# Attention and top-2 experts on one Trainium2 core: GpSimd's row scatters in another order, some of them behind a wait for the scores

## The chip, the cores and the metric

The kernel runs on one core of one Trainium2 chip. The metric is the device time of a whole launch in microseconds (us); the figure of a kernel is the median of its runs.

## The reference, cut to what matters

There are 16 batches of 256 tokens of 128 numbers. Each batch is normalised, goes through causal attention whose weights are squared scores (16 heads, chunks of 64), and is added back. Then each token is normalised again, a gate picks two of 8 experts, and of the experts' results the one of the later expert counts for the token:

```
A = jnp.einsum('bhcf,bhsf->bhcs', qi, ki) ** 2 * mask
...
o = (inter_o + intra_o) / (inter_z + intra_z + EPS)[..., None]
...
for i in range(n_exp):
    wi = wf[:, i:i + 1]
    h = jax.nn.relu(xf * wi @ w1[i] + b1[i])
    y = h @ w2[i] + b2[i]
    out = jnp.where(wi > 0, y, out)
```

## The kernel before, in words

The work has two stages. The **attention stage** handles a batch in every period of a software pipeline, written out by hand for each engine: `for p in PERIODS`, p from 2 to 14. In period p, TensorE makes the scores of batch p-1 (`core`) in three units, `score(core, 0)`, `(core, 1)`, `(core, 2)`, all into the same PSUM tile `sc`. ScalarE squares each unit into SBUF (`square`, line 499), and only then may TensorE write the next unit into `sc`. GpSimd multiplies the diagonal part of each squared unit by the causal mask (`mask`, line 660). TensorE multiplies the masked units of the batch before (`late`, p-2) by the values (`weigh_first`, `weigh_second`), and VectorE turns and divides the result (`spread`, `divide`, lines 846 to 862). VectorE also does the routing of a pair of batches: its logits (`route_logits`) in even periods, its choice (`route_sum` to `route_rows`) in odd ones, where TensorE makes a prefix sum in between (`prefix`, read at line 959). GpSimd's part is small and fixed in order: in even periods two roots (`norm1_root`, `norm2_root`, lines 665 to 675) beside the masks, and from period 6 on the scatter of a routed batch.

That scatter is two indirect DMAs (`scatter`, line 686), one for each 128 tokens: each writes 128 rows of `rows` to the places in DRAM that `slot_i` names. In period p the batch is p-6 (`send`), and both of its DMAs are issued between `mask(core, 1)` and `mask(core, 2)`. Batches 9, 10 and 11 are sent behind the periods, among the masks of the last two batches, C = 14 and Z = 15. Batches 12 to 15 are sent in the experts' stage.

In the **experts' stage** each of 39 tiles of 128 gathered rows goes through: the row load by SyncE (line 450, which waits once for all scatters of batches 0 to 11, `rows_out[0]`), ScalarE's normalisation (line 603), a transpose on TensorE (line 1258), up, relu, down, and an indirect DMA to the output by GpSimd (line 725).

The engines meet only in semaphores. TensorE's last matmul of a unit adds one to `scored`; ScalarE's `square` waits for it. GpSimd waits for `squared`, which ScalarE counts. TensorE's other signals named below are `v_done` (values made), `av_done` (weighing done), `prefix_done` and `wo_done`. For batch 15 TensorE's queue is

```
score(Z, 0)
project_o(B)
weigh_second(C)
score(Z, 1)
score(Z, 2)
weigh_first(Z)
project_o(C)
weigh_second(Z)
```

and then the transposes of the first two experts' tiles.

Of the kernel before, what the change touches and what calls it, by code (L numbers as in the profile page):

```python
# [13 lines left out]
def attention_moe_kernel(nc, x, Wq, Wk, Wv, Wo, gate_w, gate_b, w1, b1, w2, b2, out):  # L14
# [7 lines left out]
    NB, L, D = x.shape  # L22
    P = 128
    NTK = L // P
    H, F, HD = 16, 16, 8
    E, _, FF = w1.shape
    FC = FF // P
    TOK = NB * L
# [19 lines left out]
    UNITS = [[(0, 0), (0, 3), (0, 2)], [(0, 1), (1, 1)], [(1, 0), (1, 3), (1, 2)]]  # L48
    NU = len(UNITS)
    WIDTH = [sum(MEETS[c][1] - MEETS[c][0] for _, c in unit) for unit in UNITS]  # L50


# [36 lines left out]
    with ctx:  # L89
# [3 lines left out]
        def sem(name):  # L93
            return ctx.enter_context(nc.semaphore(name))
# [194 lines left out]
        scored = sem("scored")  # L289
# [50 lines left out]
        A, B, C, Z = range(NB - 4, NB)  # L340
# [5 lines left out]
        def of(p, lag):  # L346
            return p - lag if 0 <= p - lag < NB else None

        def pair_of(p, lag):

            return (p - lag) // PAIR if 0 <= p - lag < NB and (p - lag) % PAIR == 0 else None
# [18 lines left out]
        def diagonal(b, u):  # L370

            if u == 1:
                return unit(b, u)[:, :, :].rearrange("p c (n t) -> p c n t", n=2)[:, :, :, 0:CH]
            return unit(b, u)[:, :, L - CH:L + 2 * CH].rearrange("p c (n t) -> p c n t", n=3)

        def not_after(own):
            return causal[:, :].unsqueeze(1).unsqueeze(1).broadcast_to(own.shape)
# [261 lines left out]
        def _(pool):  # L639
# [13 lines left out]
            nc.gpsimd.iota(number1_i[:, :], pattern=[[1, E]], base=1, channel_multiplier=0)  # L653
            nc.gpsimd.iota(tile_i[:, :], pattern=[[1, WIDE]], base=0, channel_multiplier=0).then_inc(pool_step, 1)

            def mask(b, u):

                pool.wait_ge(squared, NU * b + u + 1)
                own = diagonal(b, u)
                nc.gpsimd.tensor_tensor(own, own, not_after(own), ALU.mult).then_inc(masked, 1)  # L660

            def norm1_root(b, at):
                n = ln1_count(b)
                pool.wait_ge(ln1_stats, ln1_stats_count(at.stop - 1))
                nc.gpsimd.tensor_scalar_add(ve1[:, at, :], mv1[:, at, :, 1], LN_EPS).then_inc(ln1_var, 1)
                pool.wait_ge(ln1_var, n)
                nc.gpsimd.tensor_tensor(rstd1[:, at, :], ve1[:, at, :], minus_half[:, 0:at.stop - at.start, :],
                                        ALU.pow).then_inc(ln1_rstd, 1)

            def norm2_root(k):  # L670
                pool.wait_ge(ln2_stats, PAIR * k + PAIR)
                nc.gpsimd.tensor_scalar_add(of_pair(ve2, k), of_pair(rows, k)[:, :, :, FACTOR],
                                            LN_EPS).then_inc(ln2_var, 1)
                pool.wait_ge(ln2_var, k + 1)
                nc.gpsimd.tensor_tensor(of_pair(rstd2, k), of_pair(ve2, k), minus_half[:, :, :],
                                        ALU.pow).then_inc(ln2_rstd, 1)

            def scatter(b, parts=range(NTK)):
                pool.wait_ge(slots_ready, b // PAIR + 1)
                if b % PAIR == 0 and 0 in parts:  # L680

                    reach = [min(-(-PT * P * k // (PADDED * P)), REGION // (PADDED * P)) for k in (b // PAIR, b // PAIR + 1)]
                    for i in range(*reach):
                        pool.wait_ge(pads_in[i], 16)
                for j in parts:
                    nc.gpsimd.indirect_dma_start(  # L686
                        out=region, out_offset=bass.IndirectOffsetOnAxis(ap=slot_i[:, b, j:j + 1], axis=0),
                        in_=rows[:, b, j, :], in_offset=None).then_inc(rows_out[b // (PAIR * EARLY)], 16)
# [12 lines left out]
            nc.gpsimd.tensor_copy(tile_no[:, :], tile_i[:, :])  # L701
            pool.wait_ge(causal_made, 1)
            mask(0, 0)
            nc.gpsimd.memset(pad_rows[:, :, :], 0.0)
            nc.gpsimd.iota(rows[:, :, 0, IDCOL].bitcast(i32), pattern=[[L, NB]], base=CH, channel_multiplier=1)
# [5 lines left out]
            pool.wait_ge(pool_step, 6)  # L711
            nc.gpsimd.memset(pad_rows[:, :, IDCOL].bitcast(i32), NOWHERE).then_inc(pool_const, 1)
            mask(0, 1)
            norm1_root(2 * PAIR, slice(2 * PAIR, 3 * PAIR))
            mask(0, 2)

            def early_y(t, e):
# [13 lines left out]
            for p in PERIODS:  # L731
                core, send, logits = of(p, CORE), of(p, SEND), pair_of(p, LOGITS)
                if pair_of(p, -2) is not None and p > PAIR:
                    norm1_root(p + 2, slice(p + 2, p + 2 + PAIR))
                mask(core, 0)
                if logits is not None:
                    norm2_root(logits)
                mask(core, 1)
                if send is not None:
                    scatter(send)  # L740
                mask(core, 2)

            scatter(NB - 7, [0])
            mask(C, 0)
            scatter(NB - 7, [1])
            mask(C, 1)
            scatter(NB - 6, [0])
            mask(C, 2)
            scatter(NB - 6, [1])
            scatter(NB - 5)  # L750
            for u in range(NU):
                mask(Z, u)
            norm2_root(LAST - 1)
# [800 lines left out]
```

## Time and profile before

| | us |
|---|---|
| median of 3 runs | 263.91 |
| lowest and highest run | 263.85, 266.90 |
| the profiled execution: its own time | 264.14 |
| its span, first to last instruction | 262.4 |
| mean granted TensorE clock, share of full | 0.98 |

The span is what the profile covers; 1.7 us of the profiled execution's own time lie around it. All positions below are microseconds from the start of the span. In the profile PE is TensorE, PEld its weight load, DVE VectorE, ACT ScalarE, POOL GpSimd and SP SyncE. In a name such as `q_sb0`, the profile leaves the number out. Matmuls stand at line 1255, the helper that issues them; they are told apart by what they write and read.

### The profile page before, as it was taken

Reading aid. Unit: us, or ns where it says so; the run is one execution under the profiler, and the core shown is the slowest. Engines: PE = TensorE matmul, PEld = TensorE weight load, DVE = VectorE, ACT = ScalarE, POOL = GpSimd, SP = SyncE. Lnnn points to the kernel's source line nnn. Section 1 sums busy time; section 2 is a strip of 40 time slices with the busy share of each in tenths; the row PEclk is TensorE's granted clock in tenths of the full one; section 3 lists DMA queues with packets and bytes.
Section 4 is the critical chain, followed back from the end, with each engine's and each line's share of the span. In section 5 each row is a group of like instructions: output and inputs, shape, how many; then the busy total and the mean of one; then the engine's idle time right before and its main releaser. Section 6 shows DMA issues by size and latency. Waiting matters only on the chain.

```text
span 262.4 us, 9353 instructions
## 1 busy us (share of the span) xinstructions
PE 234.3 (89%) x3248; PEld 190.6 (73%) x3248; DVE 171.0 (65%) x709; ACT 169.6 (65%) x331; POOL 178.9 (68%) x188
## 2 busy tenths in 40 slices
PE   7899999999989989989989976899773999999993
PEld 3676777787767767667667654689563999999992
DVE  5884547878868868867857695588261555555652
ACT  2587967987787787787696644387143475666630
POOL 5786566669889889789769885647754454545555
PEclk9999999999999999999999996899999799999999
DMA  4899999999940000000000004866432478767310
GB/s 135 226 267 328 349 357 357 358 358 351 347 128 14 13 22 22 5 23 23 2 22 23 25 31 120 220 177 197 123 121 80 111 217 271 212 184 210 109 45 8
DMA packets 31710, 40.61 MB, mean 155 GB/s; under 512 B 3586, under 2 KB 24484, under 8 KB 31664
## 3 DMA queue, kind: packets, MB, share of 16 engines
q1 hardware_dynamic: 29392, 35.76, 45.1%
q0 software_dynamic: 2272, 4.25, 4.8%
q8 instruction: 27, 0.44, 0.7%
q14 instruction: 19, 0.16, 0.2%
HBM read 17.98 MB, written 22.48 MB: 154 GB/s over the span
## 4 chain that ended last, share of the span: by engine, by line
PE 72%; ACT 15%; another core or an unknown queue 6%; issue 3%; POOL 2%; DVE 1%; ACTq 1%; POOLq 0%
PE sc L1255 35%; PE av L1255 22%; ACT scores L499 13%; PE p L1255 12%; PE p L1258 3%; ACT hT L616 1%; POOL out L725 1%; POOL scores L660 1%; ACT xw L603 1%; ACT xwT L598 1%; ACTq L616 1%; DVE xnT L1084 0%; DVE q_sb L832 0%; DVE k_sb L827 0%
## 5 line engine op out<-in xcount | busy, mean ns | idle before, releaser
L499 ACT ACTIVATE scores<-sc 128x1792 f32<-128x1792 f32 (+1 forms) x48 | 76.5, 1594 | 35.6 <-PE sc L1255 31.8
L660 POOL TENSOR_TENSOR scores<-scores,causal 128x768 f32<-128x768 f32 (+1 forms) x48 | 79.0, 1646 | 27.8 <-ACT scores L499 27.6
L1255 PE MATMUL sc<-q_sb,k_sb 32*128 32x128 f32 (+3 forms) x1024 | 53.5, 333 | 10.6 <-ACT scores L499 9.2
L1255 PEld LDWEIGHTS sc<-q_sb,k_sb 32*128 32x128 f32 x1024 | 41.6, 188 | 28.2 <-ACT scores L499 21.3
L725 POOL DMA_INDIRECT out<-y_sb,xr x39 | 38.2, 979 | 32.6 <-issue 21.9
L616 ACT ACTIVATE hT<-sc,b_sb 128x128 f32<-128x128 f32 x92 | 28.1, 367 | 38.7 <-PE sc L1255 24.9
L1255 PE MATMUL sc<-xwT,w_t 128*128 128x128 f32 x312 | 42.8, 280 | 1.3 <-issue 1.3
L1255 PE MATMUL av<-scores,v_ext 128*32 128x256 f32 (+3 forms) x1024 | 39.9, 308 | 1.2 <-issue 1.0
L1255 PEld LDWEIGHTS sc<-xwT,w_t 128*128 128x128 f32 x312 | 39.0, 195 | 1.7 <-issue 1.7
L686 POOL DMA_INDIRECT expert_rows<-rows,slot_i x32 | 32.0, 999 | 10.6 <-issue 7.2
L1255 PEld LDWEIGHTS av<-scores,v_ext 128*32 128x32 f32 x1024 | 26.0, 112 | 12.0 <-issue 5.4
L1178 DVE TENSOR_SCALAR hT<-sc,b_sb 128x128 f32<-128x128 f32 x64 | 19.5, 346 | 20.9 <-PE sc L1255 18.2
L1255 PE MATMUL av<-w_sb,hT 128*128 x160 | 22.4, 285 | 0.2
L1255 PE MATMUL p<-w_sb,hT 128*128 x152 | 20.8, 280 | 0.4
L1255 PEld LDWEIGHTS av<-w_sb,hT 128*128 128x128 f32 x160 | 20.1, 197 | 0.8 <-issue 0.8
L603 ACT ACTIVATE xw<-xr 128x128 f32<-128x128 f32 x39 | 19.7, 514 | 0.6 <-DMA xr<-expert_rows 0.6
L1255 PEld LDWEIGHTS p<-w_sb,hT 128*128 128x128 f32 x152 | 18.5, 192 | 1.5 <-issue 1.2
L821 DVE TENSOR_SCALAR k_sb<-p,parity 128x512 f32<-128x512 f32 x15 | 11.3, 750 | 10.4 <-ACT k_sb L522 10.4
L1258 PE MATMUL p<-ident,xw 128*128 128x128 f32 x39 | 11.1, 284 | 7.6 <-ACT xwT L598 6.7
L1255 PE MATMUL p<-xnT,wq_sb 128*128 128x256 f32 x62 | 17.4, 402 | 0.0
L846 DVE STREAM_TRANSPOSE u_sb<-av 128x512 f32<-128x512 f32 x16 | 11.4, 715 | 9.1 <-PE av L1255 8.7
L1255 PE MATMUL p<-xnT,wk_sb 128*128 128x256 f32 x62 | 16.3, 384 | 0.9 <-DVE xnT L1084 0.5
(197 smaller groups left out, 333.9 us busy)
## 6 DMA issues: line engine op xcount, KB each, us to landing
expert_rows<-pad_rows SPq DMA_DIRECT2D x11, 1572.0 KB, 18.3
w_t<-in_L_ffn_w SPq DMA_DIRECT2D x39, 256.0 KB
xr<-expert_rows SPq DMA_DIRECT2D x39, 65.5 KB, 2.4
rows<-in_L_attn_hidden_states SPq DMA_DIRECT2D x16, 128.0 KB, 2.8
out<-y_sb,xr POOLq DMA_INDIRECT x39
b_sb<-in_L_ffn_b SPq DMA_DIRECT2D x1, 512.0 KB, 6.4
expert_rows<-rows,slot_i POOLq DMA_INDIRECT x32
wk_sb<-in_L_attn_Wk SPq DMA_DIRECT2D x1, 128.0 KB, 2.4
```

Source lines behind the costliest of these rows:

```text
L499: nc.scalar.activation(unit(b, u)[:, :, :], sc[:, :, 0:WIDTH[u]], ACT.Square, scale=Q_SCALE).then_inc(squared, 1)
L598: nc.scalar.copy(xwT[t % XWT][:, :], xw_bank[:, 0:P]).then_inc(xwT_ready, 1)
L603: nc.scalar.activation(xw[t % XW][:, :], xr[t % XR][:, 0:D], ACT.Identity, bias=xr[t % XR][:, MEAN:MEAN + 1], scale=xr[t % XR][:, FACTOR:F ...
L616: ins = nc.scalar.activation(hT[t % HT][:, c * P:(c + 1) * P], up_bank[t % 2][c // (FC // 2)][:, at:at + P], ACT.Relu, bias=b1_sb[:, bass. ...
L660: nc.gpsimd.tensor_tensor(own, own, not_after(own), ALU.mult).then_inc(masked, 1)
L686: nc.gpsimd.indirect_dma_start(out=region, out_offset=bass.IndirectOffsetOnAxis(ap=slot_i[:, b, j:j + 1], axis=0), in_=rows[:, b, j, :], i ...
L725: nc.gpsimd.indirect_dma_start(out=out.rearrange("b l d -> (b l) d"), out_offset=bass.IndirectOffsetOnAxis(ap=xr[t % XR][:, IDCOL:IDCOL + ...
L821: nc.vector.tensor_scalar(k_sb[b % 2][:, :, :, 1, :], by_chunk(p5[:, :]), parity[:, 1:2], None, ALU.mult).then_inc(k_ready[1], 1)
L846: nc.vector.transpose(u_sb[:, :, :, :, :].rearrange("p n g r w -> p g n (r w)"), av[:, :].rearrange("p (g n w) -> p g n w", g=NG, w=STRIP) ...
L1178: ins = nc.vector.tensor_scalar(hT[t % HT][:, c * P:(c + 1) * P], up_bank[t % 2][1][:, at:at + P], b1_sb[:, bass.ds(e * FC + c, 1)], 0.0, ...
L1255: return nc.tensor.matmul(o, lhsT=l, rhs=r, start=start, stop=stop)
L1258: return nc.tensor.transpose(o, i, ident[:, :])
```

## The change

In a period with a scatter, its first DMA is issued right behind `mask(core, 0)`, and its second one behind a new wait of GpSimd for the third unit's scores, `scored` of `(core, 2)`. In even periods `norm2_root` comes between the two DMAs and `mask(core, 1)` moves behind the second; in odd ones `mask(core, 1)` comes between them. Behind the periods the same kind of wait stands ahead of three DMAs: batch 10's first waits for `scored` of (C, 2), batch 10's second for (Z, 0), batch 11's second for (Z, 1). No instruction is removed, and nothing changes on another engine.

```diff
+            def behind_scores(b, u):
+
+                pool.wait_ge(scored, NU * b + u + 1)
+
...
                 mask(core, 0)
+                if send is not None:
+                    scatter(send, [0])
                 if logits is not None:
                     norm2_root(logits)
-                mask(core, 1)
+                else:
+                    mask(core, 1)
                 if send is not None:
-                    scatter(send)
+                    behind_scores(core, 2)
+                    scatter(send, [1])
+                if logits is not None:
+                    mask(core, 1)
                 mask(core, 2)
 
             scatter(NB - 7, [0])
             mask(C, 0)
             scatter(NB - 7, [1])
             mask(C, 1)
+            behind_scores(C, 2)
             scatter(NB - 6, [0])
             mask(C, 2)
+            behind_scores(Z, 0)
             scatter(NB - 6, [1])
-            scatter(NB - 5)
+            scatter(NB - 5, [0])
+            behind_scores(Z, 1)
+            scatter(NB - 5, [1])
```

## Rows read from the trace of the kernel before

**Rows 1.** The page: busy time of TensorE, and the chain by engine.
```profile
PE 234.3 (89%) x3248; PEld 190.6 (73%) x3248; DVE 171.0 (65%) x709; ACT 169.6 (65%) x331; POOL 178.9 (68%) x188
...
PE 72%; ACT 15%; another core or an unknown queue 6%; issue 3%; POOL 2%; DVE 1%; ACTq 1%; POOLq 0%
```

**Rows 2.** Busy time by period, from a unit-0 score to the next: p = 5, 7, 8, 13, 14.
```profile
core 0: us, PE busy (x) PEld busy (x) DVE busy (x) ACT busy (x) POOL busy (x), PEclk, DMA share, GB/s
46.39:55.47 9.08, 9.04 (x167) 6.88 (x167) 8.09 (x34) 7.74 (x12) 4.96 (x4) 1.00 1.07 360
...
64.47:74.83 10.36, 9.07 (x163) 6.86 (x163) 8.14 (x33) 7.72 (x12) 7.88 (x6) 1.00 1.02 329
74.83:83.89 9.06, 8.95 (x158) 6.74 (x159) 6.82 (x33) 7.60 (x11) 8.45 (x8) 1.00 0.06 16
...
122.70:133.05 10.35, 9.07 (x164) 6.86 (x164) 7.61 (x29) 7.72 (x12) 7.87 (x6) 1.00 0.09 28
133.05:142.11 9.06, 8.95 (x159) 6.74 (x159) 5.88 (x26) 6.84 (x9) 7.34 (x7) 1.00 0.01 2
```

**Rows 3.** Timeline of the odd period p = 11, around its two scatter DMAs.
```profile
start us, us, engine line op out<-in xcount [idle before <-releaser]
109.80 1.16 PE L1255 MATMUL sc<-q_sb,k_sb 32*128 32x256 f32 x24
...
110.59 1.01 POOL L686 DMA_INDIRECT expert_rows<-rows,slot_i  x1 [0.16 <-issue]
...
111.34 0.37 DVE L855 RECIPROCAL p<-p 128x32 f32<-128x32 f32 x1
...
111.91 0.96 POOL L686 DMA_INDIRECT expert_rows<-rows,slot_i  x1 [0.30 <-issue]
111.93 1.66 ACT L499 ACTIVATE scores<-sc 128x1792 f32<-128x1792 f32 x1 [2.09 <-PE sc L1255]
...
113.52 0.20 DVE L959 TENSOR_TENSOR p<-av,base 128x32 f32<-128x32 f32 x1 [0.88 <-remote]
```

**Rows 4.** Timeline of the even period p = 12 and the start of p = 13.
```profile
119.90 0.72 DVE L846 STREAM_TRANSPOSE u_sb<-av 128x512 f32<-128x512 f32 x1 [1.40 <-PE av L1255]
...
122.70 1.16 PE L1255 MATMUL sc<-q_sb,k_sb 32*128 32x256 f32 x24
122.76 0.96 POOL L686 DMA_INDIRECT expert_rows<-rows,slot_i  x1 [0.30 <-issue]
...
123.30 0.59 ACT L516 COPY q_sb<-p 128x512 f32<-128x512 f32 x1
...
124.30 1.67 ACT L499 ACTIVATE scores<-sc 128x1792 f32<-128x1792 f32 x1 [0.41 <-PE sc L1255]
```

**Rows 5.** GpSimd's groups by form, 74.8 to 142 us: count, busy, mean ns.
```profile
L660 POOL TENSOR_TENSOR scores<-scores,causal 128x768 f32<-128x768 f32 x14 | 25.6, 1826 | 5.9 <-ACT scores L499 5.8
L686 POOL DMA_INDIRECT expert_rows<-rows,slot_i x14 | 14.1, 1009 | 3.3 <-issue 3.1
L660 POOL TENSOR_TENSOR scores<-scores,causal 128x512 f32<-128x512 f32 x7 | 8.9, 1276 | 2.0 <-ACT scores L499 2.0
```

**Rows 6.** Timeline behind the periods, batches C and Z.
```profile
151.05 1.01 POOL L686 DMA_INDIRECT expert_rows<-rows,slot_i  x1 [0.70 <-DVE slot_i L986]
...
155.40 0.96 POOL L686 DMA_INDIRECT expert_rows<-rows,slot_i  x1 [0.30 <-issue]
155.69 0.93 PE L1255 MATMUL sc<-q_sb,k_sb 32*128 32x192 f32 x16
...
156.66 0.96 POOL L686 DMA_INDIRECT expert_rows<-rows,slot_i  x1 [0.30 <-issue]
...
158.56 1.45 ACT L499 ACTIVATE scores<-sc 128x1536 f32<-128x1536 f32 x1 [2.95 <-remote]
...
160.06 2.09 PE L1255 MATMUL sc<-q_sb,k_sb 32*128 32x256 f32 x24 [3.44 <-ACT scores L499]
...
164.45 0.88 ACT L603 ACTIVATE xw<-xr 128x128 f32<-128x128 f32 x2 [0.57 <-DMA xr<-expert_rows]
...
167.79 0.30 PE L1258 MATMUL p<-ident,xw 128*128 128x128 f32 x1 [0.33 <-issue]
```

**Rows 7.** Busy time in the stretch of batch Z's last unit, columns as in 2.
```profile
160.00:162.20 2.20, 2.14 (x28) 1.77 (x32) 1.48 (x10) 0.01 (x1) 1.27 (x1) 0.50 0.85 228
```

## The prediction

> **What bounds the kernel now.** I read the page first: TensorE is busy 89% of the span and makes up 72% of the chain that ended last; ScalarE has 15%, GpSimd itself 2%, and 6% go to a queue that the page can't name [rows 1]. So GpSimd's own work is hardly on the path. A reorder of it can pay only through something that GpSimd does to the others. The second view, busy time by period, shows where to look. The odd period p = 5, which has no scatter, takes 9.08 us with TensorE busy 9.04 of them. The odd period p = 7 takes 10.36 us and p = 13 takes 10.35, with the same 9.07 us of TensorE work; p = 9 and 11 are alike. Even periods, with as many scatter DMAs, stay at 9.06 [rows 2]. So each of the four odd periods 7, 9, 11, 13 holds about 1.28 us in which TensorE does nothing, and p = 5 says that the choice and prefix of an odd period alone don't cause it.
>
> The timeline of p = 11 shows the first part of it. The scores of unit 2 end at 109.80 + 1.16 = 110.96, and ScalarE, which had been idle for 2.09 us and needs nothing else, starts its square at 111.93. The first scatter DMA runs on GpSimd from 110.59 to 111.60, the second from 111.91 [rows 3]. The signal of TensorE thus arrives 0.97 us late, 0.33 after the end of the DMA in whose time it was sent. VectorE's read of the prefix at 113.52 has the same look: 0.65 after the second DMA's end at 112.87, with 0.88 idle ahead of it. Yet VectorE's own chain goes on within the DMA: its reciprocal starts at 111.34 behind a wait on VectorE's semaphore [rows 3]. What is held back is TensorE's signals. The second part is at the start of the odd period: unit 0's scores end at 122.70 + 1.16 = 123.86 and the square starts at 124.30, 0.44 late and 0.58 behind the end (123.72) of the even period's second DMA. ScalarE was free at 123.89, as its copy shows [rows 4]. 0.97 + 0.37 less about 0.07 of normal hand-over is the 1.28.
>
> My reading is a rule: a signal of TensorE sent while an indirect DMA is being issued comes out 0.3 to 0.6 us after that issue ends. The Trainium skill, page "SBUF — State Buffer", section "Who interferes with whom", says that only the port pair that VectorE and GpSimd share causes contention, and that TensorE and ScalarE never wait on anyone. By that rule the late starts would have some other cause; it gets a rival below. The trace doesn't contradict it word for word, as it speaks of SBUF ports, but the hand-over of 0.97 us is there.
>
> **The change, part by part.** The instructions are the same, so every term is a place. I follow the pair of periods 12 and 13.
>
> *Even period, first DMA behind mask(core, 0).* It would run from about 118.8 to 119.9. TensorE's signal of the weighing is due just then: VectorE starts its turn at 119.90, having waited 1.40 us for it [rows 4]. So this signal, `av_done`, is the one that is now held, by 0.3 us or a little more. VectorE is busy 5.9 to 6.8 us of an even period [rows 2], so the delay is taken up before the next thing that TensorE needs of it. Unit 2's scores come out about 1 us after this DMA's end, past any hold that I saw. Cost 0, with 0 to 0.3 us for each even period as the bounds.
>
> *Even period, second DMA behind the wait.* GpSimd reaches the wait at about 121.2, behind `norm2_root`; the scores were signalled by 121.0. The DMA runs from 121.35 to 122.4, and unit 0's scores of the next period end at 123.86, over a second past any hold. The square starts at about 123.93 rather than 124.30. Queued behind the DMA are mask(core, 1) and mask(core, 2): 1.28 + 1.83 us [rows 5], done by 125.6, as now. TensorE weighs them in the next period from about 126.6 on.
>
> *Odd period.* The first DMA falls between unit 1's and unit 2's scores; mask(core, 1) follows, and the wait for unit 2's scores ends with the signal on time. The second DMA then lies beside the square of 1.66 us [rows 3], which ScalarE now does at once; `v_done` and `prefix_done`, held until it ends, are wanted only when ScalarE has done that square and when VectorE has done its divide. Gain: the 0.97 us less 0.07. Together 1.28 us a pair.
>
> *GpSimd's own load.* This is where the cover is thin. It is busy 8.45 us in an even and 7.88 us in an odd period [rows 2], 16.3 a pair, and the gaps ahead of four DMAs, 0.16 to 0.30 each [rows 3], make it 17.2. The pair now lasts 19.4 and would last 9.06 + 9.07 = 18.1. So GpSimd keeps 0.9 us of slack a pair, and the period can't fall below TensorE's 9.07 in any case.
>
> The four odd periods give 4 x 1.28 = **5.1 us**. Period 6 already has 9.0 us of length and gives nothing of its own.
>
> *Behind the periods.* Batch 9's two DMAs don't move. Batch 10's first waits for `slot_i` until 151.05 already [rows 6], so its new wait costs nothing; its second follows unit (Z, 0)'s scores by a hair now, and the wait only makes that sure. Batch 11 is what changes. Unit (Z, 1)'s scores end at 155.69 + 0.93 = 156.62, while DMAs run back to back, the last from 156.66 to 157.62, and the square starts at 158.56: 1.94 us late, 0.94 behind the end of the last DMA [rows 6]. With the last one held, the signal comes out behind the DMA that ends at 156.36. By the 0.58 us seen behind a second DMA [rows 4] that is 156.94, so the square comes 1.6 us earlier. TensorE's wait of 3.44 us shrinks with it. In the present trace the next scores take 2.09 us rather than 1.16, with the granted clock at 0.50, that is 1.2 GHz instead of 2.4, behind that idle time [rows 6, 7]. If the clock stays up, 0.9 us more come here, and some in the weighing. The transposes at 167.79 that open the experts' stage would then meet the row loads instead: ScalarE's first normalisations begin at 164.45 and take 0.88 [rows 6], so some 0.6 us on, with its copy of the result and the loads up to 0.45 later behind the last scatter, 165.5 is what the rows allow if those loads were truly late, and 164.9 if only ScalarE was. Gain between 1.6 and 2.9; I take **2.2 us**, as both the clock and the loads are open.
>
> *The experts' stage* has the same order. Its two bursts of four scatters, where I suspect most of the 6% of the unnamed queue [rows 1], stay. Nothing is gained there, but where the bursts meet the tiles may shift by part of a tile: 1.2 us either way, my estimate from half of a tile's share (95 us for 39 tiles).
>
> **Sum.** 264.14 (the profiled execution's own time) - 5.1 - 2.2 = 256.8. It stands 0.23 above the median of the runs, so the median I predict is **256.6 us**. Its own range is 255.0 to 258.2: 1.2 for the experts' stage and 0.6 below, 0.3 us for some even periods above.
>
> **The rivals.**
> *The hold moves with the DMA.* For it: the first DMA now meets `av_done`, and the hold after a DMA reached 0.94 us [rows 6]; with 0.94, unit 2's scores in the even period are just touched. Against it: single DMAs with a gap behind them show 0.33 [rows 3]. If half of the 5.1 is lost so, 264.14 - 2.6 - 1.6 - 0.23 = 259.7. Chance 0.16.
> *GpSimd becomes the bound.* Its new wait listens to TensorE, whose signals are the ones held. If each of the two waits of a pair costs one full hold of 0.97 us [rows 3], GpSimd needs 17.2 + 1.9 = 19.1 a pair and the pair shrinks by 0.3 only: 264.14 - 1.2 - 1.6 - 0.23 = 261.1. Chance 0.08.
> *Slower.* The same place, with a larger price: the masks queued behind a held DMA are what TensorE weighs next. If the two first DMAs or waits of a pair cost 1.94 us each, the longest hold in the trace [rows 6], GpSimd needs 21.1 a pair, 1.7 more than the 19.4 now; over four and a half pairs that is 7.6 lost and 1.6 regained: 269.9. It decides against the kernel from 1.1 us for each DMA upward. Against it: all 14 DMAs of the steady part take 1.0 us on the mean [rows 5], whatever VectorE did beside them. Chance 0.04. The Trainium skill, page "SBUF — State Buffer", section on the bandwidth-pool intuition, names a cause for it: a DMA issued by GpSimd that takes about 620 ns alone took about 3100 ns beside a VectorE copy in a two-port mode. By that figure, taken as an estimate, a moved DMA would lose 2.5 us and each pair with two of them 5; the rows show no DMA of that length.
> *The cause is another one.* If TensorE's signal is late for a reason tied to the period and not to the DMAs (the page's rule above), the reorder moves nothing: 263.9. Against it: p = 5 against p = 7. Chance 0.07.
> *More than I count*, when the clock stays up and the bursts fall better: 254.4. Chance 0.03.
>
> **How the numbers follow.** The forecast has 0.62, and the five others the 0.38 left. The range from 254.4 to 260.6 holds the forecast, the first rival and the last; beyond it are GpSimd as the bound, no effect and slower, 0.19 together. This kernel can be told from no change at about 2%, that is outside 258.6 to 269.2. Faster by over 2%: the forecast, the last case and a fifth of the first rival's spread, 0.68; within: 0.29; slower: 0.03.
>
> **What would show it.** Periods 7 to 13 all of 9.1 us by the view of busy time; the square of unit 2 within 0.1 us of the scores' end in odd periods, and unit 0's too; VectorE's turn in even periods 0.3 us later against TensorE; each scatter DMA still 1.0 us. Behind the periods the square of (Z, 1) 0.3 us behind its scores, a TensorE clock of 1.00 in the next unit, and one DMA behind it. I am wrong if an indirect DMA holds signals for a microsecond past its end, if the masks of batch p-1 come in behind TensorE's weighing, or if what the odd periods lose isn't bound to the DMAs.

## The result and the profile after

| | before | after |
|---|---|---|
| median of 42 runs each, us | 264.76 | 263.06 |
| lowest, highest, us | 263.25, 434.27 | 260.37, 266.39 |
| profiled execution: span, own time, us | 262.4, 264.14 | 264.0, 265.80 |

The 434.27 us is one run alone; the next highest of the kernel before is 266.90. The ratio after to before is 0.9908, with a 95% interval of [0.9889, 0.9926]: the change gains 0.9%, some 2.4 us (1.7 by the two medians), where 7.3 were forecast. The time is 2.5 us above the upper end of the range. The ratio leaves out the slower executions of a kernel, over 1.5% above its fastest, and the profiled one of the kernel after is one of 12 such among 44, 2.7 us above the median. So the steps are read inside the trace, from one mark to the next, and the totals only from the medians and the ratio.

The page of the kernel after: busy time of TensorE, the granted clock in 40 slices, and the chain by engine. They answer to [rows 1].

```profile
PE 236.0 (89%) x3248; PEld 191.7 (73%) x3248; DVE 171.5 (65%) x709; ACT 170.0 (64%) x331; POOL 179.5 (68%) x188
...
PEclk9999999999769999999999997999999799999999
...
PE 74%; ACT 8%; issue 5%; POOL 5%; another core or an unknown queue 4%; DVE 2%; DMA 1%; ACTq 1%; POOLq 0%
```

ScalarE's share of the chain fell from 15 to 8%. That is what the forecast wanted. But "issue" (time in which an engine waited for nothing that the profile shows) and GpSimd grew from 3 and 2% to 5 and 5%, and the clock has a dip in the slices from 66 to 79 us that the forecast knows nothing of. Busy time by period says where. The view is that of [rows 2], here for p = 5, 6, 7, 8, 9, 12, 13, 14, each from its unit-0 scores to the next period's:

```profile
core 0: us, PE busy (x) PEld busy (x) DVE busy (x) ACT busy (x) POOL busy (x), PEclk, DMA share, GB/s
46.72:55.73 9.01, 8.97 (x167) 6.81 (x167) 7.83 (x31) 7.44 (x11) 4.64 (x3) 1.00 1.06 358
55.73:64.77 9.04, 8.93 (x160) 6.72 (x159) 6.31 (x28) 7.58 (x11) 4.85 (x4) 1.00 1.06 345
64.77:81.14 16.37, 11.73 (x167) 8.37 (x167) 8.83 (x35) 7.97 (x12) 11.74 (x11) 0.79 0.70 221
81.14:90.14 9.00, 8.89 (x158) 6.68 (x158) 6.42 (x30) 7.54 (x11) 8.39 (x9) 1.00 0.06 19
90.14:99.42 9.28, 9.28 (x167) 7.06 (x167) 8.46 (x34) 7.80 (x12) 8.14 (x7) 1.00 0.05 16
117.71:126.70 8.99, 8.88 (x160) 6.67 (x159) 5.79 (x26) 7.52 (x11) 8.38 (x9) 1.00 0.05 17
126.70:135.97 9.27, 9.27 (x167) 7.05 (x167) 7.93 (x30) 7.80 (x12) 8.13 (x7) 1.00 0.06 17
135.97:145.03 9.06, 8.98 (x160) 6.79 (x159) 5.67 (x24) 6.77 (x9) 7.34 (x7) 1.00 0.05 17
```

The odd periods came down from 10.35 to 9.28, and the even ones are at 8.99 to 9.06. From the start of period 8 to that of batch C it is now 145.03 - 81.14 = 63.89 us, where it was 142.11 - 74.83 = 67.28: 3.39 gained. But period 7, the first in which a gain was due, takes 16.37 us instead of 10.36: **6.0 lost**, and TensorE is busy for 11.73 of the 16.37 with a clock of 0.79. The timeline of GpSimd just ahead of it, from mask(core, 0) of period 6 on, has the cause:

```profile
start us, us, engine line op out<-in xcount [idle before <-releaser]
58.84 1.83 POOL L664 TENSOR_TENSOR scores<-scores,causal 128x768 f32<-128x768 f32 x1
66.53 1.24 POOL L690 DMA_INDIRECT expert_rows<-rows,slot_i  x1 [5.86 <-issue]
67.80 0.26 POOL L676 TENSOR_SCALAR ve<-rows 128x4 f32<-128x4 f32 x1
68.14 1.04 POOL L679 TENSOR_TENSOR rstd<-ve,minus_half 128x4 f32<-128x4 f32 x1
```

The mask ends at 60.67. The first scatter DMA of batch 0, which has moved up behind it, starts at 66.53, after 5.86 us for which the profile names no releaser. `norm2_root` is queued behind it. The chain of waits goes from there through VectorE, which needs the root for the router's logits and makes the next input behind them, to TensorE, which stands still in period 7 for that input (VectorE and TensorE, 64 to 73 us):

```profile
69.22 0.20 DVE L911 TENSOR_TENSOR p<-p,rstd 128x32 f32<-128x32 f32 x1 [4.96 <-POOL rstd L679]
...
71.45 2.08 PE L1269 MATMUL p<-xnT,wk_sb 128*128 128x256 f32 x4 [4.64 <-DVE raw_x L853]
```

Those four matmuls take 2.08 us, against 1.13 for the same four of a steady period: behind the idle time the granted clock was 0.50 (71.40 to 73.60 us), the 1.2 GHz level, and adds its part to the 6.0.

Of the steady periods, the odd one p = 11 answers to [rows 3], the even one p = 12 to [rows 4]. Timeline of unit 2's scores and unit 0's next, with the DMAs and squares at them:

```profile
113.36 1.01 POOL L690 DMA_INDIRECT expert_rows<-rows,slot_i  x1
...
114.63 1.25 PE L1269 MATMUL sc<-q_sb,k_sb 32*128 32x256 f32 x24
...
115.92 1.66 ACT L499 ACTIVATE scores<-sc 128x1792 f32<-128x1792 f32 x1 [1.25 <-PE sc L1269]
...
122.80 1.09 POOL L690 DMA_INDIRECT expert_rows<-rows,slot_i  x1 [0.18 <-issue]
...
123.76 1.16 PE L1269 MATMUL sc<-q_sb,k_sb 32*128 32x256 f32 x24
...
124.25 0.72 DVE L860 STREAM_TRANSPOSE u_sb<-av 128x512 f32<-128x512 f32 x1 [1.75 <-PE av L1269]
124.98 1.66 ACT L499 ACTIVATE scores<-sc 128x1792 f32<-128x1792 f32 x1 [1.19 <-PE sc L1269]
...
126.70 1.16 PE L1269 MATMUL sc<-q_sb,k_sb 32*128 32x256 f32 x24
...
127.92 1.67 ACT L499 ACTIVATE scores<-sc 128x1792 f32<-128x1792 f32 x1
```

In the odd period the scores end at 115.88 and the square starts at 115.92: the 0.97 us of [rows 3] are gone. In the even one VectorE's turn starts 0.36 behind the DMA's end at 123.89, a signal of the weighing held as forecast, and unit 2's square starts 0.06 behind its scores (124.92). Unit 0's scores of the next period end at 127.86 and its square starts at 127.92: the late 0.44 us of [rows 4] are gone as well.

Behind the periods, answering to [rows 6] and [rows 7]:

```profile
157.36 1.01 POOL L690 DMA_INDIRECT expert_rows<-rows,slot_i  x1 [0.17 <-issue]
158.48 0.93 PE L1269 MATMUL sc<-q_sb,k_sb 32*128 32x192 f32 x16
158.67 0.96 POOL L690 DMA_INDIRECT expert_rows<-rows,slot_i  x1 [0.30 <-issue]
160.38 1.45 ACT L499 ACTIVATE scores<-sc 128x1536 f32<-128x1536 f32 x1 [1.99 <-PE sc L1269]
160.62 0.96 POOL L690 DMA_INDIRECT expert_rows<-rows,slot_i  x1 [0.99 <-PE sc L1269]
161.88 1.99 PE L1269 MATMUL sc<-q_sb,k_sb 32*128 32x256 f32 x24 [2.47 <-ACT scores L499]
...
169.13 0.30 PE L1272 MATMUL p<-ident,xw 128*128 128x128 f32 x1 [0.31 <-issue]
```
```profile
161.90:163.90 2.00, 2.00 (x28) 1.66 (x32) 1.82 (x9) 0.00 (x0) 2.00 (x2) 0.54 0.32 72
```

Unit (Z, 1)'s scores end at 159.41, the DMA at 159.63, the square starts at 160.38, so 0.97 late instead of 1.94. The next scores still take 1.99 us at a granted clock of 0.54, close to the 1.2 GHz level.

From batch C's first scores to the first transpose of the experts' stage it is 169.13 - 145.03 = 24.10 us, where it was 167.79 - 142.11 = 25.68. The rest of the span is 94.87 us, where it was 94.61. In this one trace: 0.3 before period 7, 6.0 in it, -3.4, -1.6 and 0.3, together +1.6 for the span. The other executions are 2.7 faster on the median, which a shorter stall in them would explain, as this is by far the largest term; there is no second trace of this kernel to show it.

### The profile page after: what moved, and what is told of

Read it like the earlier page. It is cut to its first block, busy times and chain, and to the rows that moved or that the text cites. A ratio compares the mean times of both kernels' runs of the same rounds, so it can differ in the third digit from the quotient of the medians.

```text
span 264.0 us, 9364 instructions
## 1 busy us (share of the span) xinstructions
PE 236.0 (89%) x3248; PEld 191.7 (73%) x3248; DVE 171.5 (65%) x709; ACT 170.0 (64%) x331; POOL 179.5 (68%) x188
## 3 DMA queue, kind: packets, MB, share of 16 engines
q1 hardware_dynamic: 29392, 35.76, 44.7%
## 4 chain that ended last, share of the span: by engine, by line
PE 74%; ACT 8%; issue 5%; POOL 5%; another core or an unknown queue 4%; DVE 2%; DMA 1%; ACTq 1%; POOLq 0%
PE sc L1269 30%; PE av L1269 23%; PE p L1269 18%; ACT scores L499 6%; PE p L1272 3%; POOL scores L664 2%; DVE xn L798 1%; ACT hT L616 1%; DMA rows<-in_L_attn_hidden_states 1%; POOL out L729 1%; POOL rstd L671 1%; ACT xw L603 0%; POOL expert_rows L690 0%; ACT xwT L598 0%
## 5 line engine op out<-in xcount | busy, mean ns | idle before, releaser
L1269 PE MATMUL sc<-q_sb,k_sb 32*128 32x128 f32 (+3 forms) x1024 | 54.4, 335 | 4.3 <-ACT scores L499 3.1
L1269 PEld LDWEIGHTS sc<-q_sb,k_sb 32*128 32x128 f32 x1024 | 42.4, 189 | 21.4 <-ACT scores L499 13.6
L690 POOL DMA_INDIRECT expert_rows<-rows,slot_i x32 | 32.7, 1023 | 18.7 <-issue 11.3
L1269 PE MATMUL p<-xnT,wk_sb 128*128 128x256 f32 x62 | 17.7, 408 | 5.5 <-DVE raw_x L853 4.6
L1269 PE MATMUL av<-w_sb,hT 128*128 x160 | 21.6, 278 | 0.2
L1269 PE MATMUL p<-w_sb,hT 128*128 x152 | 21.4, 285 | 0.4
L1269 PEld LDWEIGHTS p<-w_sb,hT 128*128 128x128 f32 x152 | 19.1, 198 | 1.5 <-issue 1.2
L1269 PEld LDWEIGHTS av<-w_sb,hT 128*128 128x128 f32 x160 | 19.4, 192 | 0.9 <-issue 0.8
```

What stands on the lines that cost most here:

```text
L690: nc.gpsimd.indirect_dma_start(out=region, out_offset=bass.IndirectOffsetOnAxis(ap=slot_i[:, b, j:j + 1], axis=0), in_=rows[:, b, j, :], i ...
L1269: return nc.tensor.matmul(o, lhsT=l, rhs=r, start=start, stop=stop)
```

## The experiments

Each ratio is to the kernel before on the same chip, with its 95% interval; medians beside it. The first group asks whose the stall at batch 0 is, the second whether the signals were really held, the third what the waits and the tail are worth, the last whether more is to be had. What is called the kernel with the first batch in its old place is that of the first experiment, on which several later ones are built.

### Undo the first batch alone

```
                 mask(core, 0)
+                if send == 0:
+                    norm2_root(logits); mask(core, 1); scatter(send); mask(core, 2)
+                    continue
```

> The changed kernel with batch 0's two DMAs alone back in their old place (period 6). In the profile of the changed kernel GpSimd sits idle for 5.86 us ahead of its very first scatter DMA, and TensorE then idles some 6 us. Theory (the stall belongs to starting the first indirect DMA while the padding writes fill the DMA queues, and comes from where it is put): the stall is gone, the kernel takes about 5 us less than the changed one, 257 to 259 us. Rival A (the stall belongs to the first indirect DMA wherever it stands): it stays, 262 to 263. Rival B (the profile's stall is a rare event): no difference from the changed kernel, and both without it.

259.91 against 264.79 us, ratio 0.9828 [0.9775, 0.9881]; span of the profiled execution 257.4. GpSimd's timeline at the same place, then busy time for p = 7 to 10:

```profile
63.14 1.24 POOL L690 DMA_INDIRECT expert_rows<-rows,slot_i  x1 [0.19 <-issue]
```
```profile
64.49:74.17 9.68, 9.25 (x167) 7.13 (x167) 8.21 (x34) 7.80 (x12) 7.94 (x7) 1.00 1.03 330
74.17:83.25 9.08, 8.98 (x158) 6.75 (x159) 6.52 (x30) 7.51 (x11) 8.48 (x9) 1.00 0.12 35
83.25:92.53 9.28, 9.28 (x167) 7.15 (x167) 8.43 (x35) 7.79 (x12) 8.02 (x7) 1.00 0.05 16
92.53:101.52 8.99, 8.88 (x159) 6.67 (x159) 6.43 (x30) 7.52 (x11) 8.38 (x9) 1.00 0.05 18
```

With batch 0 in its old place the stall is gone and the rest of the change keeps its gain. Batch C starts at 138.16, which is 3.95 us sooner than before; the tail gains 1.12 more. This is the cleanest reading of the forecast's own terms.

### The first DMA of batch 0 alone moved, in the kernel before

```
                 mask(core, 0)
+                if send == 0:
+                    scatter(send, [0])
...
-                    scatter(send)
+                    scatter(send, [1] if send == 0 else range(NTK))
```

> The kernel before with batch 0's first DMA alone moved behind the first mask. If that one place makes the stall, this kernel shows about 6 us of idle GpSimd at 61 us and takes 268 to 270 us. If the stall needs something else of the change, it takes 263.5 to 264.5 us.

270.73 against 264.79 us, ratio 1.0193 [1.0117, 1.027]. That one moved instruction costs about 5 us, and it stands still as in the kernel after:

```profile
66.56 1.24 POOL L686 DMA_INDIRECT expert_rows<-rows,slot_i  x1 [5.62 <-issue]
```

### A small indirect DMA early on

```
             norm1_root(0, slice(0, 1))
+            nc.gpsimd.indirect_dma_start(out=warm, ... in_=minus_half ...)
```

> The changed kernel with one small extra indirect DMA on GpSimd early, before the padding writes start (128 rows of 16 bytes to a tensor of its own). If the 5.86 us are GpSimd's first use of this kind of instruction (code that it must load), they move to the start where they cost less or nothing, and period 6 runs as in the others: 257 to 260 us. If they come from what the DMA queues do at 60 to 66 us, the stall stays at the first scatter: 262 to 263 us.

259.44 against 264.79 us, ratio 0.9786 [0.9728, 0.9844], and the first scatter starts 0.17 us after its mask. That fits a first use that loads something. The Trainium skill, page "GPSIMD Engine Reference", section "Instruction dispatch", tells of such a load: the first call of a freshly loaded kernel pays approximately 6 us, which is the size of the 5.86. But the warm-up also adds instructions ahead of the scatter, so a control was run beside it.

### Controls: cheap instructions and nothing else

```
                 mask(core, 2)
+                if send is None:                    # 12 in each of periods 2 to 5
+                    for _ in range(12):
+                        nc.gpsimd.memset(spare[...], 0.0)
```

> The changed kernel with 48 tiny memsets more on GpSimd in periods 2 to 5, in its idle time. If the stall is GpSimd's wait for its next block of instructions, which is fetched by DMA, it moves to another place of GpSimd's queue or goes: the time changes by up to 5 us and the 5.86 us no longer stand ahead of the first scatter. If it is tied to the first scatter, the stall stands where it was, 262 to 264 us.

260.3 against 264.79 us, ratio 0.982 [0.9767, 0.9873]; gap ahead of the first scatter 0.19. **A first-use load is out**: nothing was used earlier here, and the stall is gone. Then one memset and four in period 2 alone:

> The changed kernel with one tiny memset more on GpSimd in period 2. The 5.86 us stall stands ahead of GpSimd's first scatter in the changed kernel and not with 48 more instructions ahead of it. If it is a late block of instructions whose first one happens to be that scatter DMA, one instruction more already moves another instruction to that place: the stall is gone or stands elsewhere, 259 to 260 us if gone. If it takes a larger shift (several instructions at the boundary behave alike), it stays: 262 to 263 us.

> The same with four tiny memsets more. By the block theory the stall is gone or moved, 259 to 260 us if gone; by a theory in which only the shift by 48 took it away through the time it costs, it stays, 262 to 263 us.

One more instruction: 260.15 against 266.37 us, ratio 0.9744 [0.9659, 0.9829]; four more: 261.34, ratio 0.9798 [0.9699, 0.9898]. Both without a stall. A memset of a single element, which takes 0.09 us in its trace, makes the kernel after 1.6% faster by the two ratios. So it matters where the scatter stands in GpSimd's program, not what it does or when. The same single memset in the kernel with only the one DMA moved:

> The kernel b1 (before, batch 0's first DMA behind the first mask, 270.7 us with 5.6 us of idle GpSimd) with one tiny memset more on GpSimd in period 2. If the stall comes from which instruction stands at a place of GpSimd's queue, it is gone here too: 264 to 266 us. If d1 was luck of another kind, it stays at 269 to 272.

264.78 against 264.93 us, ratio 0.9997 [0.9959, 1.0035]: the whole 1.9% loss of that kernel is gone with one instruction. And 128 of them, 32 in each of periods 2 to 5:

> The changed kernel with 128 tiny memsets more on GpSimd, 32 in each of periods 2 to 5, in its idle time. The instruction fetches in the trace are of 8 KB, which is 128 instructions of 64 bytes. If the stall hangs on the first scatter's place within such a block, 128 more bring it back to the same place and the stall returns: 262 to 265 us with some 5 us of idle GpSimd at 61 us. If not, 259 to 261 us and no stall.

262.7 against 264.93 us, ratio 0.9929 [0.9887, 0.997], the stall back in a smaller size (3.18 us). GpSimd's timelines, first with the one more (on the moved DMA alone), then with the 128 more (on the kernel after):

```profile
59.98 1.24 POOL L687 DMA_INDIRECT expert_rows<-rows,slot_i  x1 [0.19 <-issue]
```
```profile
57.36 0.97 POOL L755 MEMSET spare<- 1x1 f32 x32
...
64.64 1.24 POOL L691 DMA_INDIRECT expert_rows<-rows,slot_i  x1 [3.18 <-issue]
```

A shift by 0 or by 128 instructions stalls; by 1, 4 or 48 it doesn't. That is the mark of a block of instructions; by these shifts alone the block could hold 128, 64 or 32 of them. The DMA view of the kernel after, 60 to 67 us, shows DMA engines that are full (slices of 9 but for three) and the queues that fetch instructions among them:

```profile
q1 hardware_dynamic: 1531, 2.37, 104.3%
q8 instruction: 1, 0.02, 0.9%
q14 instruction: 2, 0.02, 0.6%
```

A packet of q14 has some 8 KB: over the whole span the page has 19 of them for 0.16 MB. With 48 and with 128 instructions more on GpSimd it has 20, while q8 has 27 in every kernel, so q14 goes with GpSimd's program. The packets can be counted. From 15 to 60 us q14 has 3 of them in each of the kernels without the stall, but 2 in the kernel after and in the one with the one moved DMA; from 60 to 66.5 us it has 1 in the former and 2 in these, in the kernel after both between 63.0 and 64.1, inside the stall. With 128 instructions more it is 3 and 2, both of these between 62.4 and 63.0. Ahead of a stall, then, a block is missing that has come in the other kernels, and it comes while GpSimd stands still. For comparison the same queue in the kernel with the first batch in its old place, 60 to 67 us, then the kernel with 128 more, whole span:

```profile
q14 instruction: 1, 0.01, 0.3%
...
q14 instruction: 20, 0.16, 0.2%
```

The Trainium skill, page "Runtime: NRT & Kernel Launch", section "Instruction fetch mechanics", says that the sequencer fetches the next page of instructions by a DMA queue of its own while it executes the current one, 256 instructions in 16 KiB, and that this is mostly hidden. By that size, as an estimate, an instruction has 64 bytes and a packet of q14 holds 128 of them, which agrees with the shifts; a block of 256 doesn't, as the shift by 128 would then have moved the boundary away. And the fetch isn't hidden in this stretch: it costs 5.86, 5.62 and 3.18 us in the three traces with a stall.

### Emptier DMA engines

```
+                if i >= 2:     # the copies 2 to 10 of the padding cut to a third
+                    sp.dma_start(regions[:, lo:lo + P, :]... , pad_rows[:, 0, :]...)
+                    continue
```

> The changed kernel with nine of the eleven padding writes cut to a third (two of three padding rows are never written there), so that the DMA engines are idle by about 50 us instead of 73. GpSimd's block of instructions is fetched late in this layout. If the fetch costs 3 to 6 us only because it queues in full DMA engines, the stall at 61 us shrinks to 2 us or less and the kernel takes 259 to 260 us. If a late fetch costs the same with free engines, the stall stays at 3 us or more: 262 to 263.

264.04 against 264.9 us, ratio 0.9945 [0.9902, 0.9988]. The first scatter waits 1.44 us instead of 5.86. The DMA engines weren't free from 50 us on, as intended: q1 moves 26.10 MB instead of 35.76, but in as many packets (29392), and the DMA share is 1.25 from 30 to 62 us, where the kernel after has 1.06 from 30 to 55. They are nearly free, at 0.19, from 63.51, where the mask ahead of the scatter starts, to 66.77, where the scatter does. Up to 60 us q14 again has 2 packets and not 3, and the two late ones come between 64.7 and 65.4. So the late fetch is there in any case, and it costs less where the engines are nearly idle. The total missed its expectation of 259 to 260. In this trace TensorE itself stood still for nothing named, earlier, when the engines were still full:

```profile
38.88 0.49 PE L1273 MATMUL sc<-q_sb,k_sb 32*128 32x128 f32 x4 [0.99 <-issue]
...
48.23 0.47 PE L1273 MATMUL p<-wv_sb,xnT 128*64 128x72 f32 x8 [2.36 <-issue]
```

and q8, the other instruction queue, moved a packet just ahead of each (35 to 37 and 44.5 to 46 us). Whether q8 belongs to TensorE, and why this kernel has such waits there and the others don't, is not settled.

### No scatters in the periods

```
-                if send is not None:
-                    scatter(send)
```

> The kernel before without the scatters of batches 0 to 8 (their rows are never written for the experts, the number waited for is lower by 18 DMAs); all else as before. By my rule that an indirect DMA holds TensorE's signals, the odd periods 7, 9, 11, 13 fall from 10.35 to about 9.07 us and the kernel takes 5 us less than before, 259 to 260. By the rule that TensorE and ScalarE wait on nobody, the periods stay at 10.35 us and the time at 264 to 265.

This kernel leaves the rows of batches 0 to 8 out, so its results are wrong and only its times are of use. 259.8 against 266.37 us, ratio 0.974 [0.9654, 0.9827]. Two steady periods of this kernel, an odd and an even one:

```profile
82.02:91.13 9.11, 9.07 (x167) 6.91 (x167) 8.11 (x34) 7.77 (x12) 4.96 (x4) 1.00 0.01 2
91.13:100.14 9.01, 8.90 (x160) 6.69 (x159) 6.73 (x32) 7.55 (x11) 7.33 (x7) 1.00 0.01 3
```

From period 7 to batch C it takes 72.5 us, where the kernel before took 77.6: the 5.1 that were forecast for the four odd periods. What these lost is bound to the DMAs. The rival with another cause is out, and with it, for this kernel, the rule of the Trainium skill, page "SBUF — State Buffer", section "Who interferes with whom", read widely: TensorE's signals do wait on something. What it says of ports isn't touched.

### Without the waits, and the tail alone

```
             def behind_scores(b, u):
-                pool.wait_ge(scored, NU * b + u + 1)
+                pass
```

> The kernel a1 (the change with batch 0 in its old place) with every new wait for the scores taken out, the new order kept. My rule says that a signal is held only if it is sent within a DMA. In odd periods GpSimd reaches the wait with the scores' signal 0.3 to 0.5 us away; without the wait the DMA starts ahead of the signal and holds it by up to 0.9 us: periods 7 to 13 rise from 9.3 to about 10 us, 2 to 4 us more than a1 in all. If the waits are only decoration (the new places alone do it), the time stays within 0.5 us of a1.

This is the kernel with the first batch in its old place, less every new wait: 260.22 against 264.93 us, ratio 0.9802 [0.9739, 0.9865], not to be told from 0.9828 with them, where 2 to 4 us of loss were expected. Its odd periods take 9.2 us (the first one 9.6) and not 10. Its timeline of period 11 says why. GpSimd comes to the DMA when the scores are just out:

```profile
108.91 1.24 PE L1275 MATMUL sc<-q_sb,k_sb 32*128 32x256 f32 x24
...
110.14 1.01 POOL L690 DMA_INDIRECT expert_rows<-rows,slot_i  x1 [0.17 <-issue]
110.18 1.67 ACT L499 ACTIVATE scores<-sc 128x1792 f32<-128x1792 f32 x1 [1.24 <-PE sc L1275]
```

The scores end at 110.15, 0.01 us into the DMA, and the square starts at once: a signal that close to a DMA's start isn't held. In the periods the order does all of it here, and the waits are a guard. Behind them the wait for (Z, 1) does work: the stretch from Z's first square to its last is 8.3 us without it and 7.3 with it. The tail of the change alone, in the kernel before:

> The kernel before with only the part behind the periods changed (batch 10 and 11 with their three waits). In the profile of a1 this part was worth 1.1 us where I had counted 2.2. Expected 1.1 us less than before (263.5 against 264.7). If it is worth nothing by itself, no difference; if my 2.2 was right and a1 hid some, 2.2 less.

263.91 against 264.93 us, ratio 0.9945 [0.9907, 0.9982]: 1.5 us [0.5, 2.5] for a term that the traces put at 1.1 and 1.6.

### Can more be had

Eight scatters of the experts' stage, one per tile from tile 3 on, in place of two bursts of four, with the first batch in its old place:

```
-                if t in (3, 5):
-                    for b in (A, B) if t == 3 else (C, Z):
-                        scatter(b)
+                if 3 <= t < 11:
+                    scatter(A + (t - 3) // NTK, [(t - 3) % NTK])
```

> The changed kernel with batch 0's scatter in its old place (as in a1), and in the experts' stage the eight scatter DMAs of batches 12 to 15 one for each tile from tile 3 on instead of two bursts of four. In the profile of a1 ScalarE waits 1.8, 3.6, 2.6 and 3.8 us there for an unnamed queue. If these waits are TensorE's signals held by a burst, each shrinks to under 1 us and the kernel takes 6 to 10 us less than a1: 250 to 254. If they are something else (weights that come late), they stay: 259 to 260.

258.91 against 266.37 us, ratio 0.9727 [0.965, 0.9804], the lowest of all and faster than both kernels. Of the 6 to 10 us expected over its parent (the first batch in its old place, 0.9828) it shows 1.0 by the medians and 2.7 by the ratios, and the intervals overlap. The output's own indirect DMAs run between them, and ScalarE still has long waits for TensorE's signals:

```profile
190.94 1.14 ACT L616 ACTIVATE hT<-sc,b_sb 128x128 f32<-128x128 f32 x4 [4.71 <-PE sc L1274]
```

The other one puts the even period's first DMA ahead of mask(core, 0), behind a wait for unit 1's scores, to spare `av_done`:

```
+                if send is not None and send > 0 and logits is not None:
+                    behind_scores(core, 1)
+                    scatter(send, [0])
+                    mask(core, 0)
...
```

> The kernel a1 with another order in even periods from 8 on: the first DMA ahead of mask(core, 0) and behind a wait for unit 1's scores, so that it is over before TensorE's signal of the weighing. In a1 that signal is held 0.4 us and the odd periods take 9.2 us and not 9.06. If that hold is the cause, odd periods take 9.06 to 9.1 and the kernel 0.5 to 0.8 us less than a1. If GpSimd's time is the limit instead, the masks come later and the even periods grow, by 0.3 us or more each: slower than a1.

259.98 against 264.9 us, ratio 0.9779 [0.9721, 0.9837], not to be told from its parent (the first batch in its old place). And both together:

> The even-period order of f3 together with the spread scatters of g1. If both gains are real and apart: 0.5 to 0.8 us less than g1. If the even-period order costs, slower than g1 by as much as f3 is slower than a1.

260.51 against 264.9 us, ratio 0.9839 [0.9767, 0.9911]: nothing that shows is added.

## Why the prediction was wrong

**The mechanism in the steady periods was right.** TensorE's signals are held by indirect DMAs. The odd periods fell from 10.35 to 9.28 and without scatters to 9.11; ScalarE's late starts in the periods are gone. The rule behind it was drawn a little too narrow and too wide at once: in [rows 4] the held signal was sent at 123.86, 0.14 us after the DMA's end, and in the kernel without the waits one sent 0.01 us after a DMA's start wasn't held.

**The step that failed is the place of the first occurrence.** The prediction has "Period 6 already has 9.0 us of length and gives nothing of its own", and of the even period's first DMA "Cost 0, with 0 to 0.3 us for each even period as the bounds". For periods 8 to 14 that held. For batch 0 in period 6 it cost 5.86 us of GpSimd's time and 6.0 of period 7's. The bounds were taken from steady rows only, and the first scatter of all had no row of its own in them. What the moved DMA meets there is not a signal or a port but the arrival of its own block of instructions, by DMA, while the padding writes fill the DMA engines. One memset takes it away, 128 bring it back, the missing packet of q14 comes inside the stall, and with nearly idle engines the stall is 1.44. This is shown. How much of the 5.86 the full engines add rests on that one trace. Of the other places in a block only 1, 4 and 48 further on were tried; why the block is there in time at those and not at this one stays open. That q14 is GpSimd's own queue is read from its packets, which grow with GpSimd's program; the profile doesn't name it.

I had one rival on the losing side with the same queue behind it, masks and `norm2_root` waiting behind a long DMA. It had the right queue and the wrong delay: no DMA in any trace took more than 1.24 us, and the latest square in any trace came 2.03 us behind its scores, in the tail of the kernel without the scatters in the periods, next to the 1.94 of [rows 6].

**Steady term.** 4 x 1.28 = 5.1 us was forecast and 3.95 came with the first batch undone. Period 7 kept 9.68, 0.6 above the forecast, as its predecessor had the old order. The other three came to 9.28 and not 9.07, 0.2 each. TensorE is busy for all of those 9.28: unit 2's scores take 1.25 us rather than 1.16, next to the odd period's first DMA, which is 0.09 of the 0.2. With the first DMA of even periods moved ahead of mask(core, 0), `av_done` came on time, but even periods went from 9.0 to between 9.1 and 9.3 and the odd ones stayed at 9.24 to 9.27. So `av_done` was rightly priced at 0, and the 0.2 lie at the odd period's own DMA; that last step is argued.

**GpSimd's load.** Right: 8.38 and 8.13 us of a pair of 18.3, no new bound. The waits that I priced as a rival show no cost, and no gain either in the periods.

**Behind the periods.** 2.2 us forecast; 1.1 in the trace with the first batch undone, 1.6 in the one after. Two parts were mis-sized. The hold after the DMA at (Z, 1) is 0.75 us and not 0.58. And the next scores still took 1.99 us at a granted clock of 0.54, where the upper half of the term needed it up. The wait of 2.47 us ahead of them, still left of the 3.44, doesn't decide that: behind waits of 2.46 to 2.52 us the same unit took 1.16 us in three other traces (48 instructions more, the spread scatters, the even period's earlier DMA) and 2.09 in two (the first batch in its old place, both together). What sets the clock there stays open, and with it part of what the tail is worth from run to run.

**The experts' stage.** Its order didn't move and neither did its time: 94.61 before, 94.87 after.

**The sum, repaired.** 264.14 - 0.23 = 263.9, less 3.95 and 1.1 is 258.9 with the first batch in its old place; measured 259.91 and, by the ratio, 264.76 x 0.9828 = 260.2. The kernel as it is, is 2 us above that by its ratio (0.9908 against 0.9828). That is less than the 6.6 by which the two profiled spans differ (264.0 and 257.4). With the lowest of its 42 runs at 260.37 and the highest at 266.39, the stall would have to vary from run to run, or the clock, whose mean is 0.952 to 0.974 in the executions above 264.5 us and 0.957 to 0.993 in the others. Two traces of other kernels have stalls of 5.62 and 3.18 at that place, but there is one trace of this one alone, so this is argued.

## What to carry to other kernels

Reordering work on an engine that isn't the bound pays when it takes indirect DMAs out of the time in which TensorE signals, and in the steady periods here the order did it and not the wait. Before a place in an instruction stream is priced from steady rows, look at its first occurrence too, and at what else goes through the same DMA engines there. When an engine stands still ahead of an instruction with no releaser in the profile, add one cheap instruction in front as a control: if the stall vanishes, suspect the supply of instructions rather than the instruction, then shift by a whole block to bring it back, and count the packets of the instruction queues on both sides.

## What the runs showed of the hardware

- GpSimd waited for its own instructions for 3.18 to 5.86 us with the DMA engines full (343 to 355 GB/s from 60 to 67 us), and for 1.44 us with them nearly idle. The stall went with a shift of 1, 4 or 48 instructions and came back with one of 128.
- The hold of a TensorE signal grows with the DMAs ahead of it: 0.33 us behind the end of a single one [rows 3], 0.58 behind a second [rows 4], 0.75 behind the second of the tail after the change, 0.94 behind three in a row [rows 6].
- A signal sent 0.14 us after a DMA's end was still held [rows 4]; one sent 0.01 us after a DMA's start wasn't. Matmul ends are modelled in the profile, so the hundredths carry little.
- The same unit of scores behind the same wait of TensorE (2.46 to 2.52 us) took 1.16 us in some executions and 2.09 in others, with the granted clock at 0.94 to 1.00 and at 0.50.
- The scatter DMA takes 0.95 to 1.24 us of GpSimd's time in every trace, the longest being the first of the program in all but the one with the early small DMA.
